# Gates as rows from transposed keys, expert weight splits on GpSimd, and a new order of steps, in a fused attention and expert kernel

## The edit

The host passes the keys a second time, transposed, and ScalarE's queue and SyncE's queue load them; the key transposes on TensorE go away. The gates are formed as rows at once, with the gate weights (padded from 16 to 32 columns) as the stationary operand and up to four sequences in four column groups; three sets of sequences (2, 4, 2) replace two. Logarithm, running sum and running maximum then go along the rows, and only two transposes for each set bring columns back. GpSimd forms the low parts of the eight expert weight halves (ScalarE scales the weight in place for it), and the row weights of the routed tokens. ScalarE forms two of the eight head scales that GpSimd formed with a power. The expert down-projection and the transpose ahead of it use 128 rows for the second half, where 48 hold data. All step lists are new, and the queue order of the later `ctx` loads with them.

```diff
-SETS = [(0, 2), (2, 8)]
+SETS = [(0, 2), (2, 6), (6, 8)]
+ROWS = 32
+EARLY = 2
-END = X0 + 4 * NT + 60
+END = 845
-             wlo=[52, 55, 58, 61, 64, 67, 94, 96, 98, 100, 102, 104, 106, 108], gate_w=[58], efeat=tiles(1),
+              wlo=[145, 148, 242, 293, 307, 314], norms=[147, 170, 204, 234, 262, 306, 342, 399], variances=[176,
...
-              whi=[50, 53, 56, 59, 63, 70, 93, 94, 95, 95, 95, 98, 104, 106], fill=[60, 70, 70, 73, 84],
+              227, 256, 300, 338, 395], norms=[151, 174, 206, 237, 265, 310, 345, 401], scales=[185, 189], fill=[224,
+              232, 316, 325, 326], xhi=[225, 233, 346, 348, 367, 374, 467, 470], x2_cols=[239, 248, 360, 365, 383,
...
 SyncE, the loads
             for b in range(SETS[1][0], B):
                 sp.dma_start(x_sb[:, b, :], x[b]).then_inc(in_x[b], 16)
-                sp.dma_start(ctx_sb[:, b, :], ctx_in[b]).then_inc(in_c[b], 16)
+                sp.dma_start(k_sb[:, b], keys[b]).then_inc(in_k[b], 16)
             for i in range(PIECES):
                 c0, c1 = piece(i)
                 sp.dma_start(w_up[:, c0:c1], up[c0:c1].rearrange("c p w k f -> p c w k f")).then_inc(in_up[0][i], 16)
+            for b in range(SETS[1][0], B):
+                sp.dma_start(ctx_sb[:, b, :], ctx_in[b]).then_inc(in_c[b], 16)
...
 GpSimd
             def key_parities(b):
-                pool.wait_ge(qk_in, b + 1)
+                pool.wait_ge(in_k[b], 16)
...
+            def low_weights(k):
+                _, whole, parts = weights_of(NC_SH + k)
+                pool.wait_ge(whi_ok, NC_SH + k + 1)
+                pool.tensor_tensor(parts[1], whole, parts[0], ALU.subtract).then_inc(elo_ok, 1)
+            def row_weights(g):
+                r = g % 2
+                b0, q0 = GB * g, 2 * r
+                top, mine, whole = (place[:, r, i] for i in range(1, 4))
+                pool.wait_ge(slot_ok, g + 1)
+                if g >= 2:
+                    pool.wait_ge(xs_in[g - 2], 2 * GB * 16)
+                pool.tensor_copy(xrow[:, q0:q0 + GB, :, E].bitcast(I32), tok[:, b0:b0 + GB, :])
+                link(pool.tensor_tensor(mine, top, whole, ALU.mult))
+                link(pool.tensor_tensor(top, whole, mine, ALU.subtract))
...
 ScalarE
             def qk_columns(b):
                 act.wait_ge(qk_full, b + 1)
-                act.activation(qk[:, b].rearrange("p c s -> p (c s)"), qk_bank(b)[:, :], ACT.Copy).then_inc(qk_in, 1)
+                act.activation(q_sb[:, b].rearrange("p c s -> p (c s)"), qk_bank(b)[:, 0:E], ACT.Copy).then_inc(qk_in, 1)
             def high_weights(c):
-                act.activation(parts[0], whole, ACT.Copy, scale=wmul[:, p:p + 1]).then_inc(whi_ok, 1)
+                last = act.activation(parts[0], whole, ACT.Copy, scale=wmul[:, p:p + 1])
+                if p:
+                    last = act.activation(whole, whole, ACT.Copy, scale=wmul[:, p:p + 1])
+                last.then_inc(whi_ok, 1)
...
 VectorE (the old gates, forget_logs and gate_scans go)
+            def gate_rows(s):
+                n = rows_of(s)
+                log, least, total, a = (gate_row[0:n, s, i, :] for i in range(4))
+                dve.wait_ge(abs_ok, s + 1)
+                link(dve.tensor_scalar(least, pT[0:n, S:2 * S], bias_sb[0:n, 1:2], 0.0, ALU.add, ALU.min))
                 dve.wait_ge(glog_ok, s + 1)
+                link(dve.tensor_tensor(least, least, log, ALU.subtract))
+                link(dve.tensor_tensor_scan(total, ones[0:n, :], least, 0.0, ALU.mult, ALU.add))
+                dve.scalar_tensor_tensor(out=a, in0=pT[0:n, 0:S], scalar=bias_sb[0:n, 0:1], in1=total,
+                                         op0=ALU.add, op1=ALU.subtract).then_inc(a_ok, 1)
...
 TensorE (the old gate_rows with its five products goes)
-            def qk_columns(b):
-                pe.wait_ge(in_c[b], 16)
+            def q_columns(b):
                 if b >= 2:
                     pe.wait_ge(qk_in, b - 1)
-                for c in range(2):
-                    pe.transpose(qk_bank(b)[:, (2 + c) * S:(3 + c) * S], ctx_sb[:, b, c * P:(c + 1) * P], id32)
...
-                for i in range(4):
-                    last = pe.matmul(o, qk[:, b, i, :], wqk[:, i, :], start=(i == 0), stop=(i == 3))
+                for gate in range(2):
+                    for i in range(4):
+                        for b in range(b0, b1):
+                            r = ROWS * (b - b0)
+                            last = pe.matmul(pT[r:r + ROWS, gate * S:(gate + 1) * S], wqk[:, i, gate, :],
+                                             (q_sb[:, b, i, :] if i < 2 else k_sb[:, b, i - 2, :]),
+                                             start=(i == 0), stop=(i == 3), tile_position=(0, r))
...
-                pe.transpose(pO[0:F2, S:2 * S], h_ex[:, j % 2, P:FM], id32).then_inc(hT_full, 1)
+                pe.transpose(pO[:, S:2 * S], h_ex[:, j % 2, P:2 * P], id32).then_inc(hT_full, 1)
...
-                pe.matmul(pM[:, 0:E], hT[0:F2, j % 2, 1, :], w[1], start=False, stop=True).then_inc(M_full, 1)
+                for i in range(2):
+                    last = pe.matmul(pM[:, 0:E], hT[:, j % 2, i, :], w[:, i, :], start=(i == 0), stop=(i == 1))
```

More of the change, by code:

```diff
@@ L41 @@
 XR, YR = 12, 8
-SETS = [(0, 2), (2, 8)]
-FF = [98, 127, 154, 182]
-X0 = 216
-END = X0 + 4 * NT + 60
[L49 to L65, removed]
@@ L74 @@
[L74 to L82, removed]
-              wlo=[52, 55, 58, 61, 64, 67, 94, 96, 98, 100, 102, 104, 106, 108], gate_w=[58], efeat=tiles(1),
-              eout=tiles(8))
@@ new lines @@
+ROWS = 32
+EARLY = 2
+END = 845
+PE_AT = dict(qk_cols=[19, 29, 40, 42, 46, 48, 63, 65], scores=[23, 105, 121, 133, 145, 164, 177, 193, 205, 218, 231,
+             266, 291, 309, 322, 337], gates=[33, 55, 76], gate_cols=[62, 75, 96], wmax=[100, 171], outputs=[111,
+             126, 141, 151, 169, 182, 198, 210, 226, 237, 264, 288, 307, 327, 348, 359], o_cols=[138, 160, 190, 224,
+             244, 296, 335, 391], x2_cols=[236, 243, 354, 358, 375, 422, 476, 478], logits=[251, 370, 434, 487],
+             up=[253, 259, 330, 343, 362, 367, 380, 385, 404, 409, 426, 431, 453, 459, 467, 482, 489, 498, 509, 514,
+             527, 532, 544, 550], places=[271, 400, 448, 504], down=[350, 355, 372, 376, 393, 397, 438, 441, 445,
+             450, 464, 473, 494, 501, 506, 520, 523, 537, 552, 556, 559, 563, 567, 571], xt=[570, 575, 579, 584, 591,
+             596, 606, 616, 625, 635, 644, 654, 664, 673, 683, 692, 702, 712, 721, 731, 740, 750, 760], eup=[576,
+             580, 587, 599, 607, 617, 626, 636, 645, 655, 665, 674, 684, 693, 703, 713, 722, 732, 741, 751, 761, 769,
+             778], ht=[585, 592, 597, 614, 620, 633, 640, 653, 659, 672, 678, 691, 697, 710, 716, 729, 736, 749, 755,
+             768, 776, 781, 788], edn=[593, 602, 611, 622, 630, 641, 649, 660, 668, 679, 688, 698, 707, 718, 726,
+             737, 745, 756, 764, 773, 783, 790, 796])
@@ new lines @@
+DVE_AT = dict(stats=[10, 13, 22, 26, 29, 33, 35, 40], xn=[16, 24, 31, 38, 44, 46, 54, 56], means=[42, 62, 78, 80, 81,
+              83, 85, 87], gates=[47, 67, 88], wmax=[58, 64, 74, 95, 120, 133, 151, 163], scores=[99, 115, 127, 139,
+              158, 171, 187, 199, 212, 225, 256, 282, 301, 316, 331, 343], wscales=[105, 181], gate_w=[110],
+              wlo=[145, 148, 242, 293, 307, 314], norms=[147, 170, 204, 234, 262, 306, 342, 399], variances=[176,
+              179, 210, 245, 270, 312, 365, 407], residual=[194, 205, 235, 273, 296, 337, 395, 429], x2=[218, 220,
+              248, 310, 356, 367, 414, 460], xlo=[230, 239, 349, 352, 370, 377, 471, 474], route=[254, 384, 437,
+              489], ranks=[263, 387, 440, 496], route2=[277, 410, 455, 511], places=[288, 416, 465, 516],
+              features=[324, 327, 357, 361, 374, 380, 400, 403, 422, 425, 448, 451, 462, 477, 481, 492, 503, 507,
+              521, 525, 540, 544, 556, 560], shared=[434, 485, 547, 575], tables=[529], efeat=[582, 587, 593, 608,
+              617, 628, 636, 647, 655, 666, 674, 685, 694, 704, 713, 724, 732, 743, 751, 762, 770, 776, 784],
+              eout=[597, 606, 615, 626, 634, 645, 653, 664, 672, 683, 692, 702, 711, 722, 730, 741, 749, 760, 768,
+              779, 787, 794, 800], final=[823, 826, 829, 832, 835, 838, 841, 844])
@@ new lines @@
+POOL_AT = dict(rstd=[13, 20, 26, 33, 36, 39, 42, 45], parity=[16, 29, 52, 56, 60, 68, 72, 76], gate_w=[23],
+               means=[49, 65, 85, 98, 106, 110, 113, 116], mask=[81, 89, 93, 101, 130, 146, 160, 170, 194, 204, 234,
+               239, 247, 270, 297, 314], heads=[187, 198, 216, 252, 275, 318, 368, 410], rstd2=[209, 213, 244, 293,
+               301, 354, 402, 437], weights=[305, 429, 481, 523], rows_out=[337, 441, 506, 532], elo=[360, 387, 394,
+               458, 466, 474, 490, 498], results=[599, 609, 617, 628, 636, 647, 656, 667, 675, 686, 694, 705, 713,
+               724, 732, 743, 752, 763, 771, 781, 790, 796, 803], pairs=[819, 822, 825, 828, 831, 834, 837, 840])
```

(140 more changed lines are left out.)

144 lines of the change are left out of this document (59 added, 85 removed).

## What the kernel has to compute

```python
def xattn(q, kv):                       # q = layernorm(x), k = v = ctx
    g = concat([q, kv, kv], -1)         # (8, 128, 768)
    ig, fg = g @ Wi + bi, g @ Wf + bf   # (8, 128, 16)
    F = cumsum(log_sigmoid(fg), over tokens)
    logD[s, t] = F[s] - F[t] + ig[t]    # t <= s, else -inf
    m[s] = max over t of logD[s, t]
    C = (qh @ kh.T / 4) * exp(logD - m)
    h = C / (maximum(abs(C.sum(-1)), exp(-m)) + 1e-6) @ vh
    return per_head_norm(h) * ln_scale

x = x + xattn(layernorm(x), ctx)
n = layernorm(x)
p = softmax(n @ gate_w.T)               # 8 experts, the best 2 kept
y = sum over the 2 of p_e * ((silu(n @ fc1_e.T) * (n @ fc2_e.T)) @ proj_e.T)
y += sigmoid(n @ shared_gate.T) * ((silu(n @ sfc1.T) * (n @ sfc2.T)) @ sproj.T)
out = x + y
```

## Baseline

| | |
|---|---|
| time, median of 3 | 263.81 us |
| profiled execution | 264.11 us, span 262.1 us |
| busy: TensorE / its weight loads | 197.1 us (75%) / 144.8 us (55%) |
| busy: VectorE, ScalarE, GpSimd | 158.8, 122.1, 130.0 us |
| chain that ended last | TensorE 55%, VectorE 17%, issue 8%, ScalarE 8%, DMA 7% |
| moved by DMA | 37.78 MB, 146 GB/s over the span |

### Its profile

How to read it: one execution, slowest core, us unless ns; L and a number is a source line. 1 busy time by engine, 2 the same in 40 slices (tenths; PEclk the granted TensorE clock), 3 DMA queues, 4 the chain that set the end, 5 groups by cost and what they waited for, 6 DMA issues and landing times.

```text
span 262.1 us, 4799 instructions
## 1 busy us (share of the span) xinstructions
PE 197.1 (75%) x1473; PEld 144.8 (55%) x1473; DVE 158.8 (61%) x444; ACT 122.1 (47%) x333; POOL 130.0 (50%) x155
## 2 busy tenths in 40 slices
PE   1999958650768459898779969887999999997200
PEld 0889946440555346676558748665566666664000
DVE  3785245482765999698778798881553444434034
ACT  1240493644468965956458444222554545442000
POOL 6798900473527529873885176240134334343253
PEclk9999999999999777999799999999999999999555
DMA  6949994999995202522020001023442322110095
GB/s 206 304 161 359 419 401 119 325 286 348 270 358 187 80 4 80 163 80 81 3 81 4 0 3 52 30 83 85 120 139 62 104 86 78 62 40 22 4 276 204
DMA packets 26601, 37.78 MB, mean 144 GB/s; under 512 B 2764, under 2 KB 19920, under 8 KB 26448
## 3 DMA queue, kind: packets, MB, share of 16 engines
q1 hardware_dynamic: 15584, 24.16, 27.8%
q10 hardware_dynamic: 9120, 9.10, 12.2%
q0 software_dynamic: 1872, 4.22, 4.7%
HBM read 23.55 MB, written 14.83 MB: 146 GB/s over the span
## 4 chain that ended last, share of the span: by engine, by line
PE 55%; DVE 17%; issue 8%; ACT 8%; DMA 7%; SPq 2%; POOL 1%; ACTq 0%; DVEq 0%; POOLq 0%
PE pQ L1228 8%; PE pM L1250 6%; PE pU L1187 6%; PE pD L1201 5%; PE pT L1063 5%; PE pQ L1105 5%; DVE Z L786 4%; PE pM L1249 4%; ACT Z L544 4%; PE pO L1121 3%; DVE ex L729 3%; PE pO L1239 2%; DMA Z<-ys 2%; PE pT L1210 2%; DMA x_sb<-x 1%
## 5 line engine op out<-in xcount | busy, mean ns | idle before, releaser
L461 POOL DMA_INDIRECT ys<-w_ex,kT x23 | 22.6, 983 | 49.6 <-DVE w_ex L964 49.6
L433 POOL TENSOR_TENSOR hst<-hst,half 128x16 f32<-128x16 f32 x8 | 24.2, 3027 | 36.8 <-DVE hst L805 36.8
L544 ACT ACTIVATE Z<-Z,a_tm 128x128 f32<-128x128 f32 x128 | 40.1, 389 | 3.6 <-POOL Z L426 3.6
L1187 PE MATMUL pU<-x2T,up 128*128 128x256 f16 x264 | 37.1, 295 | 5.6 <-DVE w_up L937 5.6
L1187 PEld LDWEIGHTS pU<-x2T,up 128*128 128x128 f16 x264 | 26.8, 105 | 13.2 <-DVE w_up L937 6.3
L964 DVE TENSOR_SCALAR w_ex<-pM,kT 128x256 f32<-128x256 f32 x23 | 11.1, 483 | 32.7 <-PE pM L1250 32.7
L1105 PE MATMUL pQ<-qk,kT 32*128 32x128 f32 x256 | 27.1, 372 | 3.6 <-DVE Z L786 3.6
L786 DVE SCALAR_TENSOR_TENSOR Z<-pQ,Z 128x512 f32<-128x512 f32 x32 | 20.6, 685 | 13.2 <-ACT Z L544 8.8
L1105 PEld LDWEIGHTS pQ<-qk,kT 32*128 32x128 f32 x256 | 23.0, 265 | 8.1 <-DVE Z L786 4.3
L1121 PE MATMUL pO<-Z,va 128*32 128x128 f32 x256 | 14.0, 353 | 16.9 <-DVE Z L786 16.9
L1201 PE MATMUL pD<-w_dn,w_up 128*128 128x256 f32 (+1 forms) x96 | 25.6, 392 | 1.2 <-DVE x_sb L945 1.2
(11 more groups left out here) (175 smaller groups left out, 382.5 us busy)
## 6 DMA issues: line engine op xcount, KB each, us to landing
xs<-pad ACTq DMA_DIRECT2D x5, 1677.0 KB, 15.9
Z<-m_rows SPq DMA_DIRECT2D x16, 512.0 KB, 4.6
kT<-xs SPq DMA_DIRECT2D x23, 129.0 KB, 2.1
w_ex<-up_ex SPq DMA_DIRECT2D x4, 704.0 KB, 11.5
wd_ex<-down_ex SPq DMA_DIRECT2D x1, 2048.0 KB, 17.7
Z<-ys SPq DMA_DIRECT2D x8, 256.0 KB, 5.0
x_sb<-x SPq DMA_DIRECT2D x8, 128.0 KB, 3.6
w_up<-up SPq DMA_DIRECT2D x2, 512.0 KB, 7.1
```

The costliest lines, as they stand in the source:

```text
L433: link(pool.tensor_tensor(hst[:, r, 4, :], hst[:, r, 3, :], half[:, :], ALU.pow))
L461: pool.indirect_dma_start(out=ys[:, :], out_offset=bass.IndirectOffsetOnAxis(ap=to, axis=0), in_=y_ex[:, j % YR, :], in_offset=None, bound ...
L544: last = act.activation(Z[:, n % ZB, i, :], Z[:, n % ZB, i, :], ACT.Exp, bias=a_tm[:, h:h + 1], scale=-1.0)
L1187: last = pe.matmul(pU[n % 2][:, w * TOK:(w + 1) * TOK], up16[:, c, a, w, kk, :], x2T[:, g % 2, part_x, kk, :], start=(kk == 0 and i == 0), ...
```

## Forecast, written ahead of the run

TensorE bounds the opening to about 31 us and the expert tiles; between, to about 104 us, no engine is full, with DMA then VectorE holding TensorE up. 264 - 8 (opening) - 12 (middle) = 244 us, range 232 to 257.

## On the chip

Slower: a run takes 4.0% more time than it did.

The changed kernel takes 273.31 us (median of 4 runs, 271.94 to 277.29) against 262.74 us for the kernel before beside it: a ratio of 1.040, 95% interval 1.030 to 1.050. It is slower by about 4%. Medians here are over all runs, while ratios and intervals leave out runs in a slower state of the chip (one of these four). The profiled execution took 273.76 us, its span is 272.0 us.

A forecast was written before the change was run, and what follows sets the result against it.

The forecast's parts named there:

- The way to lose that it named: Whole kernel: one late transfer or misplaced GpSimd piece holds in-order queues; about 264 us; chance of within 2% 0.09.
- Both terms that were subtracted: The opening, 8 us less, and the middle, perhaps 12 of 17 idle TensorE us filled: 264 - 8 - 12.
- the step that gave the new pieces on GpSimd no price: Middle: eight expert low parts go to GpSimd, slower there, but it has room; no us charged.
- 8 us less on the opening: Up to about 31 us, TensorE pacing: fewer transposes and row products, gates in about half their time; 8 us less.
- the sum's first term: The 8 us taken off the opening, where TensorE was said to set the pace up to about 31 us.
- 12 of the 17 idle us between 60 and 100 us: Middle: later fill, earlier second-set gate rows and expert low parts on GpSimd fill perhaps 12 of TensorE's 17 idle us.
- Later fill: Middle, 60 to 100 us: moving the zero fill later helps fill TensorE's idle time; part of the 12 us.
- The shared expert's products, which were to move earlier into the gaps: Middle: the shared matmuls, TensorE's own work, move earlier into its gaps; no separate size given.
- GpSimd gets slower pieces; there is room: Middle: GpSimd takes the eight expert low parts as slower pieces, ScalarE a second scaling copy each; both have room.
- "Nothing" from the padded down-projection: Expert tiles, TensorE full: padded down-projection and feature transposes keep their column counts, so no gain.
- an unchanged tail: End of the kernel: the tail of combining and storing stays as it was; no us taken off.

## Looking back

### Why the prediction was wrong

The forecast was 244 us (232 to 257), faster with a chance of 0.86; measured were 273.3 us against 262.7. The way to lose that it named, a late transfer or a GpSimd piece holding a whole queue, is what happened, but it was given a price of no gain, 264 us, and small odds. Both terms that were subtracted failed, and so did the step that gave the new pieces on GpSimd no price.

**The main cause.** The new order of steps put things where engines wait for them. Zero fills issued as late as 105 to 112 us held GpSimd for 12.5 us, and with it TensorE for 8.8 us; GpSimd subtractions beside VectorE work cost TensorE 4.7 us; and the maxima of an added third set of sequences, stored at 72.5 us behind eight broadcasts, left it idle for 12.5 us. With the fills early alone the kernel took 266.2 us, with the subtractions on VectorE alone 269.5 us, with the third set's store early alone 271.3 us (the last, by time alone, not told from the 273.3 us of the change). With all three it took 261.9 us, 0.991 of the kernel before where the change was 1.040: some 11 of its 273 us, about what the first two gave by themselves (7.1 and 3.8). Gates as rows, transposed keys and padding were in all these runs; they did not make it slow.

**"8 us less on the opening": wrong in what the opening leads to.** TensorE's work there did fall, by 11.7 us in the first 40 us (19.0 against 30.7), and its gate products from 13.4 us on the chain (3.43, 6.67, 3.27) to 8.7 us (3.11, 1.96, 3.63), though the first set, two column groups wide, hardly gained (3.11 against 3.43 us), and the second, four wide, also ran at a higher pace of TensorE (8 records of the first set took 1.07 us at 11 us and 0.62 us at 13.6 us). But the outputs of attention's first unit started no earlier, at 39.0 us against 38.2. The first and the last unit's outputs on TensorE, first in the kernel before, then in the changed one:

```profile
38.22 1.08 PE L1121 MATMUL pO<-Z,va 128*32 128x128 f32 x16
...
145.91 0.65 PE L1121 MATMUL pO<-Z,va 128*32 128x128 f32 x16
```

```profile
39.02 1.08 PE L1152 MATMUL pO<-Z,va 128*32 128x128 f32 x16
...
121.26 0.65 PE L1152 MATMUL pO<-Z,va 128*32 128x128 f32 x16
```

The step that failed is the sum's first term: TensorE's busy time was subtracted in a stage whose end other queues set. Attention waits for maxima that pass through DRAM, and their first store was issued at 19.1 us against 16.7. ScalarE's first decay factors, whose mask was ready at 27.7 us, then stood until 31.1 us behind logarithms of the third set's gates, and VectorE's first scores, at 35.7 us, behind the same set's rows; what this order costs was not run. The second store came 11 us earlier than before (27.4 against 38.8 us) and then took 17.5 us instead of 2.1, because 5.6 MB of weights had just been put on the same queue ahead of it; the fifth unit's broadcast was issued at 44.9 us against 40.9. The fifth unit's outputs still came 6.7 us earlier than before (58.7 against 65.4), and could have come some 3 us earlier yet: with that store put ahead of the weights, in the kernel that has the three parts corrected, they did, and the time fell from 261.9 to 258.8 us. The Trainium skill, DMA: Bandwidth & Descriptors, section "Queues, rings and completion order", says that on each DMA engine the descriptors of one issuing queue are consumed in ring order; the 17.5 us behind the weights agree.

**"12 of the 17 idle us between 60 and 100 us": wrong.** TensorE worked 25.0 of 40 us there, against 23.3. The stretch from 60 to 80 us filled as hoped (18.3 of 20), and the wait for the maxima of unit 12 (counted from 0) took it back from 80 to 100 us (6.7 of 20). "Later fill" was booked as a help. It is one where it leaves the early broadcasts alone, but 8.4 MB have to land before the first routed rows can be scattered, and these were due at 113 us. In that wait GpSimd's queue held the normalization of the next sequence too, and with it VectorE, ScalarE and TensorE. The shared expert's products, which were to move earlier into the gaps, came later: 85 of their 264 first-layer products ran before 140 us, where 130 had (with the fills early alone 132 had). So attention's lead, 24.7 us at the last unit's outputs (121.3 against 145.9), was lost behind it, and the first expert product came 9.6 us later.

**"GpSimd gets slower pieces; there is room": wrong.** Room in busy time was there, but the pieces stop VectorE. One operation on 128x8 values, 0.23 us otherwise, took 5.2 us across three subtractions in a row. The Trainium skill, SBUF — State Buffer, section "Who interferes with whom", says that GpSimd and VectorE share a port pair, that a tensor_scalar in a two-port mode contends for it, and that the loser blocks for the whole instruction. The trace agrees in kind; here the block lasted over three GpSimd instructions, not one. With the same eight subtractions on VectorE, where they cost 7.1 us, that operation took 0.23 us each time and the kernel took 3.8 us less (269.5 against 273.3 us).

**"Nothing" from the padded down-projection, and an unchanged tail: right in size, by two changes that cancel.** The padded products were not nothing on TensorE: they took 23.9 us against 30.9 (14.4 for the full rows, 16.5 for the 48 of data), 7 us less. But the stage did not stay full: TensorE worked 17.2 of 20 us between 200 and 220 us where it had worked 20.0, standing 0.15 to 0.55 us before most tiles' first products. So the expert tiles took 63.1 us against 61.9 (first product to last), and the 9.6 us by which they began later are nearly the whole loss. That the stage came out even was luck; what part padding and what part the order has in the 1.2 us was not run.

**The clock does not explain the loss.** The mean granted clock in the profiles fell from 0.935 to 0.795, but the kernel before, over 20 runs with a listed clock, had 0.79 to 0.95 at times of 262.3 to 266.0 us with no order between the two. Early in attention both ran at the same pace: 16 records of score matmuls took 2.08 us in the kernel before at 31 us, where 1.00 is listed, and 2.08 us in the changed one at 57 us, where 0.50 is (the 1.2 GHz level). And 255.5 us were reached at a profiled 0.81. The pace was not equal throughout: in the kernel before most score groups from 102 us on took 1.16 us, in the changed one most took 2.08 us to the end of attention. Its score and output matmuls took 6.5 us more in sum (47.6 against 41.1 us busy), but so they did in the kernel of 255.5 us (47.4 us), so they don't tell the slow kernel from the fast one; what they cost was not run. What the gaps did add is that matmuls came back slow after them: 12 products of the shared expert took 2.74 us right behind the 4.66 us gap and 1.47 us some four microseconds on.

**What was right.** The change did free time, more than it first showed. With five steps put elsewhere in their queues (the three parts, the second set's store, one GpSimd step) the same gates took 255.5 us, 0.972 of the kernel before (0.963 to 0.980). The range's upper bound of 257 us was reached there, and 244 us was not. In that kernel a broadcast beside fills still leaves a gap of 3.2 us, and one of 4.9 us stands behind VectorE, which was busy for 4.5 of the 4.8 us with routing and normalization steps ahead of the scores; where the rest lies was not taken apart.

### What to carry to other kernels

Before a saving on a busy engine is booked, follow what that stage hands on: if it goes through a transfer, the queue in front of that transfer sets the gain, and a small store behind megabytes of weights can land as late as the weights (17.5 us here). When the order of steps is rewritten, list for each engine what a wait in its queue holds up besides itself; here one wait on GpSimd for a late fill stopped three other engines. Work moved to GpSimd has to be priced with what it does to VectorE beside it, not by idle shares.

### What the runs showed of the hardware that was not expected

A 64 KB store took 17.5 us right behind 5.6 MB of loads on its queue, and 2.1 us (48 KB) where they had landed. VectorE's tensor_scalar operations on SBUF values were held for 5.2 us (128x8) and 5.1 us (128x256) while GpSimd ran three subtractions of 704 columns. The listed granted clock of the first 80 us was 1.00 in one profile and 0.50 from 40 us in another, with the same score matmuls taking 2.08 us in both, so here the clock was better read from the duration of equal matmuls. Of the gate products, 8 records in two column groups took 1.07 us at 11 us and 0.62 us at 13.6 us, and 16 records in four groups 0.62 us at 19 us, so at the higher pace twice the records took the same time.
